# Second edge layer of a graph network: loop groups of 28 steps, with index tables read from main memory

**Trace summary.** The page is one execution under the profiler, slowest core; times in us unless marked ns, Lnnn a source line. Parts: engine busy times, 40 slices in busy tenths (PEclk is TensorE's granted clock), DMA queues, the critical chain, the costliest instruction groups (busy, mean ns, idle before and its releaser), DMA issues.

```text
span 3705.2 us, 68616 instructions
## 1 busy us (share of the span) xinstructions
PE 2631.7 (71%) x10746; PEld 1676.9 (45%) x10747; DVE 3179.8 (86%) x13486; ACT 2258.2 (61%) x6394; POOL 2447.7 (66%) x1733
## 2 busy tenths in 40 slices
PE   2665766667788888887677777777777774666766
PEld 1224655555565566565333333333333333545554
DVE  8998788888899998995699999999999995666566
ACT  3994333333333333333588888888888876777777
POOL 0004877767777777777577777777777765656665
PEclk9997888888999999999888888888888887999899
DMA  9602466666555555555344444444444436777776
GB/s 367 233 0 55 86 128 149 151 140 137 100 100 103 101 101 98 101 102 89 117 168 159 158 163 168 168 158 158 163 169 166 158 123 218 254 247 254 249 250 216
DMA packets 307277, 576.89 MB, mean 156 GB/s; under 512 B 32005, under 2 KB 187944, under 8 KB 307214
## 3 DMA queue, kind: packets, MB, share of 16 engines
q1 hardware_dynamic: 211598, 419.86, 32.8%
q0 software_dynamic: 95616, 156.31, 21.7%
HBM read 317.16 MB, written 258.88 MB: 155 GB/s over the span
## 4 chain that ended last, share of the span: by engine, by line
DVE 48%; issue 23%; PE 10%; DMA 9%; POOL 5%; DVEq 3%; ACT 1%; POOLq 1%; ACTq 0%; SPq 0%
DVE best L1162 7%; DVE zone_c L1169 6%; DVE w L1169 6%; DMA agg<-msg,sidx 4%; DVE zone_c L1196 4%; PE banks L1557 4%; DMA w<-hs,gidx 3%; DVE zone_c L1049 2%; PE banks L1459 2%; DVE zone_c L1053 2%; DVE zone_c L1051 2%; DVE zone_c L860 2%; POOL rows_in L655 2%; DVE zone_c L862 2%; DVE cross L949 2%
## 5 line engine op out<-in xcount | busy, mean ns | idle before, releaser
L1535 PE MATMUL banks<-w,hT 128*128 128x512 f32 x1568 | 822.7, 685 | 191.8 <-ACT hT L1313 191.8
L667 POOL DMA_INDIRECT agg<-msg,sidx x400 | 654.4, 1636 | 232.4 <-issue 105.6
L655 POOL DMA_INDIRECT rows_in<-in_x,gidx x400 | 430.6, 1076 | 435.0 <-DVE gidx L911 305.2
L1535 PEld LDWEIGHTS banks<-w,hT 128*128 128x128 f32 x1568 | 336.1, 220 | 623.3 <-issue 512.4
L1196 DVE SCALAR_TENSOR_TENSOR zone_c<-banks,rdeg,zone_c 128x256 f32 x784 | 379.3, 484 | 249.3 <-PE banks L1557 199.1
L1557 PE MATMUL banks<-w,zone_c 128*128 x1568 | 426.4, 426 | 218.2 <-DVE zone_c L1196 101.2
L734 POOL DMA_INDIRECT w<-hs,gidx x392 | 371.2, 947 | 232.0 <-issue 94.4
L1459 PE MATMUL banks<-w,hT 128*128 x1600 | 472.5, 422 | 19.4 <-issue 17.8
L1230 ACT COPY msg<-banks 128x256 f32<-128x256 f32 x400 | 148.0, 370 | 551.2 <-PE banks L1470 535.3
L1557 PEld LDWEIGHTS banks<-w,zone_c 128*128 128x128 f32 x1568 | 312.6, 210 | 332.5 <-issue 287.7
L1402 PE MATMUL banks<-pick,h 128*128 128x128 f32 x1600 | 291.3, 310 | 186.4 <-ACT h L1212 122.2
(11 more groups left out here) (236 smaller groups left out, 5805.1 us busy)
## 6 DMA issues: line engine op xcount, KB each, us to landing
out_rows<-zone_c SPq DMA_DIRECT2D x196, 512.0 KB, 2.7
agg<-bias SPq DMA_DIRECT2D x2, 25344.0 KB, 97.3
zone_c<-agg SPq DMA_DIRECT2D x98, 512.0 KB, 5.4
hs<-zone_c SPq DMA_DIRECT2D x98, 512.0 KB, 3.6
zone_c<-out_rows SPq DMA_DIRECT2D x98, 512.0 KB, 5.9
rows_in<-in_x SPq DMA_DIRECT2D x97, 512.0 KB, 4.6
keyrow<-key_rows SPq DMA_DIRECT2D x100, 320.0 KB, 3.8
zone_c<-bucket_rows SPq DMA_DIRECT2D x25, 512.0 KB
```

Source lines behind the costliest of these rows:

```text
L655: pool.indirect_dma_start(out=rows_in[p][:, j, :], out_offset=None, in_=x[:, :], in_offset=bass.IndirectOffsetOnAxis(ap=gidx[p][:, j:j + 1 ...
L667: pool.indirect_dma_start(out=agg[:, :], out_offset=bass.IndirectOffsetOnAxis(ap=sidx[p][:, j:j + 1], axis=0), in_=msg[p][:, j * D:(j + 1) ...
L1535: last = mm(bank[4 + j][:, :], hT[p][:, c, j * P:(j + 1) * P], w1[:, c, :], start=(c == 0), stop=(c == KC - 1))
```

**Old kernel.**

| quantity | value |
|---|---|
| median of 3 runs | 3713.74 us (3703.91 to 3719.71) |
| profiled execution, its time | 3706.93 us |
| its span in the profile | 3705.2 us |
| VectorE busy over the span | 3179.8 us (86%) |
| TensorE / ScalarE / GpSimd busy | 2631.7 / 2258.2 / 2447.7 us |
| VectorE busy from 3200 to 3400 us | 122.46 of 200 us |
| ScalarE / TensorE / GpSimd busy there | 153.90 / 136.48 / 121.39 us |
| DMA share there | 0.78 |

**Computes.**

```python
h = relu(layernorm(x));  x = x + relu(segment_sum(einsum(h, weight[r])[edge_type, dst], src) + bias)
h = relu(layernorm(x))
h_self, h_neigh = h @ W_self, h @ W_neigh
h_sparse = maxk(h_neigh, 32)                       # 50000 rows of 256
summed = segment_sum(h_sparse[src], dst, 50000)    # 50000 edges, sorted by dst
x = x + h_self + summed / maximum(deg, 1)[:, None]
```

**Modification.** The group grows from 16 to 28 steps, and the loop body holds two groups. Both tables are stored once in main memory, and the register loads read them there. VectorE's table has one word per step (256 times the block) in place of two, from which the ring offset and the block are worked out in registers (a remainder and a quotient). TensorE waits for gathered tiles once in 7 steps instead of once in 4. ScalarE does two Abs and then one Relu of twice the width, for two steps at a time, and its semaphores count pairs.

```diff
-GROUP = 16
-HALF_GROUP = 8
+GROUP = 28
+HALF_GROUP = 14
+FETCHED = 7
...
+    place_rows = nc.dram_tensor("place_rows", [1, STEPS1 // GROUP, GROUP], I32).ap()
+    fetch_rows = nc.dram_tensor("fetch_rows", [1, STEPS1 // GROUP, GROUP + GROUP // FETCHED], I32).ap()
...
+            sp.wait_ge(words_ready, 1)
+            sp.dma_start(place_rows[:, :, :], place[0:1, :, :]).then_inc(words_stored, 16)
+            sp.dma_start(fetch_rows[:, :, :], fetch[0:1, :, :]).then_inc(words_stored, 16)
             for k in range(YG):
                 load_y(k, k)
...
-            def add_steps(i):
+            def add_steps(i, half):
                 _, words = nc.values_load_multi_w_load_instructions(
-                    place[0:1, bass.ds(i, 1), :].rearrange("o g w -> o (g w)"), engines=[mybir.EngineType.DVE],
-                    min_val=0, max_val=(YR - 1) * D, skip_runtime_bounds_check_because=KNOWN_WORDS)
-                nodes = [nc.s_assert_within(w, 0, TILES - 1, skip_runtime_bounds_check_because=KNOWN_WORDS)
-                         for w in words[GROUP:]]
+                    place_rows[0:1, bass.ds(i * 2 + half, 1), :].rearrange("o g w -> o (g w)"),
+                    engines=[mybir.EngineType.DVE], min_val=0, max_val=TILES * D,
+                    skip_runtime_bounds_check_because=KNOWN_WORDS)
                 for k in range(GROUP):
-                    to, node = y_cols[:, bass.ds(words[k], D)], rdeg[:, bass.ds(nodes[k], 1)]
+                    s, at = i * (2 * GROUP) + (half * GROUP + k), half * GROUP + k
+                    at_row = nc.s_assert_within(words[k] % (YR * D), 0, (YR - 1) * D,
+                                                skip_runtime_bounds_check_because=KNOWN_WORDS)
+                    node = nc.s_assert_within(words[k] // D, 0, TILES - 1,
+                                              skip_runtime_bounds_check_because=KNOWN_WORDS)
+                    to = y_cols[:, bass.ds(at_row, D)]
                     if k % HALF_GROUP == 0:
-                        last = nc.s_assert_within(words[GROUP + k + HALF_GROUP - 1], 0, TILES - 1)
-                        dve.wait_ge(y_ready, last // B + 1)
-                    dve.wait_ge(steps1, i * GROUP + (k + 1))
-                    if k == 0:
-                        wait_from(dve, summed, i * GROUP, i, 1)
-                    else:
-                        mine = dve.lower_val(i * GROUP + k)
-                    ins = v.scalar_tensor_tensor(to, bank[k % 8][:, 0:D], node, to, ALU.mult, ALU.add)
-                    if k > 0:
+                        last = nc.s_assert_within(words[k + HALF_GROUP - 1], 0, (TILES - 1) * D)
+                        dve.wait_ge(y_ready, last // (B * D) + 1)
+                    dve.wait_ge(steps1, s + 1)
+                    mine = None if isinstance(s, int) and s == 0 else dve.lower_val(s)
+                    ins = v.scalar_tensor_tensor(to, bank[at % 8][:, 0:D], rdeg[:, bass.ds(node, 1)], to,
+                                                 ALU.mult, ALU.add)
+                    if mine is not None:
                         ins._wait_ge(summed, mine)
                     ins.then_inc(summed, 1)
-            add_steps(0)
-            with dve.Fori(1, STEPS1 // GROUP) as i:
-                add_steps(i)
+            dve.wait_ge(words_stored, 32)
+            for half in range(2):
+                add_steps(0, half)
+            with dve.Fori(1, STEPS1 // (2 * GROUP)) as i:
+                for half in range(2):
+                    add_steps(i, half)
...
+            def near_pair(q, k):
+
+                wait_from(act, hot1_done, q - NEARS + 1, q, NEARS)
+                for j in range(PAIR):
+                    last = nc.scalar.activation(near[:, k % NEARS, j * P:(j + 1) * P], iota_f[:, 0:P], ACT.Abs,
+                                                bias=minus_key[:, bass.ds(q * PAIR + j, 1)])
+                last.then_inc(near1, 1)
+
+            def hot_pair(q, k):
+                wait_from(act, steps1, q * PAIR + (PAIR - HOTS), q, HOTS // PAIR)
+                act.wait_ge(near1, q + 1)
+                nc.scalar.activation(hot1[:, k * PAIR:(k + 1) * PAIR, :].rearrange("p k c -> p (k c)"),
+                                     near[:, k % NEARS, :], ACT.Relu, bias=ones[:, 0:1], scale=-1.0
                                      ).then_inc(hot1_done, 1)
...
-            def merge_steps(i):
+            def merge_steps(i, half):
                 _, words = nc.values_load_multi_w_load_instructions(
-                    fetch[0:1, bass.ds(i, 1), :].rearrange("o g w -> o (g w)"), engines=[mybir.EngineType.PE],
-                    min_val=0, max_val=(RING - 1) * D,
+                    fetch_rows[0:1, bass.ds(i * 2 + half, 1), :].rearrange("o g w -> o (g w)"),
+                    engines=[mybir.EngineType.PE], min_val=0, max_val=(RING - 1) * D,
                     skip_runtime_bounds_check_because="the table holds ring offsets, bounded by the ring")
                 for k in range(GROUP):
-                    if k % (GROUP // QUARTERS) == 0:
-                        pe.wait_ge(arrived, nc.s_assert_within(words[GROUP + k // QUARTERS], 1, TILES + RING))
-                    pe.wait_ge(hot1_done, i * GROUP + (k + 1))
-                    if k >= 8:
-                        pe.wait_ge(summed, i * GROUP + (k - 7))
-                    else:
-                        wait_from(pe, summed, i * GROUP + (k - 7), i, 1)
-                    mm(bank[k % 8][:, 0:D], hot1[:, k % HOTS, :], ring_cols[:, bass.ds(words[k], D)],
+                    s, at = i * (2 * GROUP) + (half * GROUP + k), half * GROUP + k
+                    if k % FETCHED == 0:
+                        pe.wait_ge(arrived, nc.s_assert_within(words[GROUP + k // FETCHED], 1, TILES + RING))
+                    if k % PAIR == 0:
+                        pe.wait_ge(hot1_done, i * (2 * GROUP // PAIR) + (at // PAIR + 1))
+                    if not isinstance(s, int) or s >= 8:
+                        pe.wait_ge(summed, s - 7)
+                    mm(bank[at % 8][:, 0:D], hot1[:, at % HOTS, :], ring_cols[:, bass.ds(words[k], D)],
                        start=True, stop=True).then_inc(steps1, 1)
```

More of the change, by code:

```diff
@@ L347, in graph_layers @@
         w0_flat = w0[:, :, :, :].rearrange("p r c d -> p (r c d)")
-        path_i = view(w0_flat, 0, [2, STEPS1], I32)
-        place = view(zone_b, 0, [STEPS1 // GROUP, 2 * GROUP], I32)
-        fetch = view(zone_b, 2 * STEPS1, [STEPS1 // GROUP, GROUP + QUARTERS], I32)
+        path_i = view(w0_flat, 0, [1, STEPS1], I32)
+        place = view(zone_b, 0, [STEPS1 // GROUP, GROUP], I32)
+        fetch = view(zone_b, STEPS1, [STEPS1 // GROUP, GROUP + GROUP // FETCHED], I32)
         tile_last = sb("tile_last", [1, NB], I32)
@@ L355, in graph_layers @@
         ring = view(w0_flat, 0, [RING, D])
-        HOTS = 8
-        near = view(zone_c, 0, [4, P])
-        hot1 = view(zone_c, 4 * P, [HOTS, P])
+        HOTS, PAIR, NEARS = 8, 2, 4
+        near = view(zone_c, 0, [NEARS, PAIR * P])
+        hot1 = view(zone_c, NEARS * PAIR * P, [HOTS, P])
         YR = 32
         YG = YR // B
-        y = view(zone_c, 12 * P, [YR, D])
+        y = view(zone_c, (NEARS * PAIR + HOTS) * P, [YR, D])
         gidx1 = two("gidx1", [P, RING], I32)
@@ L449, in graph_layers @@
         tables_mm = sem("tables_mm")
+        words_ready = sem("words_ready")
+        words_stored = sem("words_stored")
         staged1 = sem("staged1")
@@ L1123, in grouped @@
                 return row.rearrange("o (g s) -> o g s", s=GROUP)
[L1125 to L1129, removed]
+            last_fetched = grouped(tile_of[0:1, :])[:, :, FETCHED - 1:GROUP:FETCHED]
+            v.tensor_scalar(fetch[0:1, :, GROUP:], last_fetched, float(TILES - 1), float(RING), ALU.min, ALU.add)
+            v.tensor_scalar(place[0:1, :, :], grouped(node_of[0:1, :]), float(D), None, ALU.mult)
+            link(v.tensor_copy(path_i[0:1, 0, :], tile_of[0:1, :]))
             link(v.tensor_scalar(path_i[0:1, 0, :], path_i[0:1, 0, :], RING - 1, None, ALU.bitwise_and))
-            link(v.tensor_scalar(path_i[0:1, 1, :], path_i[0:1, 1, :], YR - 1, None, ALU.bitwise_and))
-            v.tensor_scalar(fetch[0:1, :, 0:GROUP], grouped(path_i[0:1, 0, :]), float(D), None, ALU.mult)
-            link(v.tensor_scalar(place[0:1, :, 0:GROUP], grouped(path_i[0:1, 1, :]), float(D), None, ALU.mult))
+            link(v.tensor_scalar(fetch[0:1, :, 0:GROUP], grouped(path_i[0:1, 0, :]), float(D), None, ALU.mult))
             dve.wait_ge(tables_mm, 3)
@@ L1138, in _ @@
                                             ALU.subtract))
+            v.tensor_copy(tmp_f[:, 0:1], dst1[:, 0:1]).then_inc(words_ready, 1)
             steps = Steps(topk_own, 2 * (TOPK // 8) * 2)
@@ L1176, in _ @@
             node_over(dve)
-            KNOWN_WORDS = "the tables hold offsets of ring slots and row blocks that the path bounds by its length"
-            def add_steps(i):
```

(53 more changed lines are left out.)

**Predicted.** VectorE's table load with its adds was taken as the bound, GpSimd's gathers (545 us) as the second. The last stage would take 545 to 580 us, near 565, 64 us off 629: 3652 us, range 3600 to 3722.

**Outcome.** The kernel now needs 0.57% more time.

The changed kernel took 3734.12 us (median of 10 runs, 3720.69 to 3744.73) against 3713.18 us before: a ratio of 1.0057, 95% interval 1.0042 to 1.0073. It is 20.9 us slower. The prediction forecast 3652 us.

What follows compares the result with a forecast made beforehand.

Steps and rivals of the forecast that it cites:

- the second bound: Last stage, GpSimd: 371.2 us busy with gathers, 94.4 of issue and 78.9 of gather waits, 545 us in all.
- What bounds the kernel before: Last stage: VectorE's 16 adds (8.28 us) and its own table load (gap about 3.95 us) set each group's period.
- The price of a word from main memory: VectorE's table load: no row showed this cost; at SBUF's 0.11 us per word the stage would take 503 us.
- its dearer case: VectorE's load at 0.2 us per word from main memory: about 20.3 us per group, 570 us for the stage.
- the step that failed: TensorE's gap of 2.63 us read as loading 20 words; no period given for its changed load.
- a slope: Between VectorE's gap for 32 words and TensorE's for 20: 0.11 us per word from SBUF.
- Storing the tables: Start of the last stage: adds a few us, mostly under the first gathers.
- The remainder and the quotient: VectorE's adds: might lengthen each add's issue, part of the slower case of 24 us per group.
- ScalarE's work on two steps at a time: Last stage, ScalarE: pairing saves work that isn't the bound; no size given.
- The strongest way to the other side: VectorE: words at 0.3 us or more and longer add issue; stage 670 us, kernel about 3755; slower given 0.14.

**Why the prediction was wrong.**

**The main cause, outright.** Reading TensorE's words from main memory made its load per group 7.64 us (a pointer load of 1.67 us and 32 words in 5.97 us) in place of 2.05 us for 20 words from SBUF. TensorE can be only 8 steps ahead of VectorE, 8 x 0.517 = 4.1 us of adds. A load of 2 us hides under that; one of 7.6 us doesn't, and TensorE became the engine that sets the period. The kernel got 0.57% slower. With TensorE's table alone put back into SBUF the kernel took 3708.5 us instead of 3734.1, and was 0.24% faster than before; with VectorE's alone put back it took 3733.5 us, a few us better at most; with both it took 3700.0 us. So of the 82 us between the forecast of 3652 and the measured 3734, 34 belong to the place of the tables; the other 48 stayed, and belong to the second bound below.

**What bounds the kernel before: right.** The prediction said that VectorE's adds (8.28 us for 16) and its own register load (a gap of 3.95 us) set the period. The trace shows that load by its name, 3.32 us at the median, and within VectorE's gap. With half the gathers left out of the kernel before, the stage fell only from 612.4 to 603.9 us, 12.3 us per group. One reading was off: the 629 us of the stage include 15.8 us of idle time ahead of the first add, so a group took 12.5 us and not 12.8.

**The price of a word from main memory: nearly right for the words, and the load as a whole missed.** The prediction took 0.2 us per word as its dearer case, without a row for it (28 x 0.517 + 28 x 0.2 + 0.4 is 20.5 us per group, where it wrote 20.3). Measured: 4.38 / 28 = 0.16 us on VectorE, 5.97 / 32 = 0.19 us on TensorE, against 0.07 to 0.10 us from SBUF. The Trainium skill, "Runtime: NRT & Kernel Launch", section "Instruction fetch mechanics", gives about 200 ns per register for loads from main memory; this case's trace comes near it, with 156 ns on VectorE and 186 ns on TensorE. What was missing in the sum is the pointer load of 1.6 us ahead of each load whose address is worked out in the loop. With it VectorE pays 0.214 us per step, against 0.207 before: half the words, and nothing won.

**TensorE's load: the step that failed.** The prediction gave a period only to VectorE and to GpSimd. It read TensorE's gap of 2.63 us as a load of 20 words and used it for a slope, but never put the changed load of 32 words against the lead of 8 steps. At its own dearer price, 32 x 0.2 + 0.4 = 6.8 us, it was already longer than 4.1 us. In the changed kernel TensorE stood still for 7.2 to 9.2 us ahead of 23 of the 28 groups and, where the timeline shows a whole group, then needed 15.0 to 15.2 us for 28 steps. The period was 629.6 / 28 = 22.5 us on average, 0.80 us per step, against 612.4 / 784 = 0.78 before.

**The clock added to it.** The granted clock from 3110 to 3600 us was 0.92 before and 0.81 after. The windows show where (the stretch and its length in us; busy time and instructions of PE, PEld, DVE, ACT and POOL; granted clock; DMA share; GB/s): two stretches behind TensorE's gap of 8.48 us in the changed kernel, and one behind a gap of 2.63 us in the kernel before.

```profile
3308.40:3313.40 5.00, 5.00 (x12) 4.01 (x13) 1.99 (x5) 2.21 (x6) 1.40 (x3) 0.50 0.09 30
3315.40:3323.50 8.10, 8.10 (x38) 6.85 (x37) 7.41 (x16) 8.10 (x26) 5.09 (x7) 1.00 0.96 301
```

```profile
3213.90:3216.00 2.10, 2.10 (x5) 1.74 (x6) 0.00 (x0) 0.72 (x3) 0.98 (x2) 0.50 1.03 376
```

In the first stretch, at the lower level of 1.2 GHz, TensorE makes six steps, 0.85 us apart; at 2.4 GHz 16 matmuls, 8 steps, took 3.71 us, 0.46 us per step. Six steps at 0.85 instead of 0.46 us are an estimated 2.3 us of a period of some 23. The kernel before paid a part of this too, behind its shorter gaps. The Trainium skill, "TensorE: Matmul & The Clock Gate", section "Part 1: The HAM clock gate (the "warmup" mystery)", says that the default state is throttled and that activity releases the throttle; the trace agrees, with 0.50 right behind the gap and 1.00 in the later stretch. How much of the period is the clock's alone was not measured.

**The second bound: seen, and sized wrongly.** The prediction put the gathers' floor at 545 us of the stage, GpSimd's busy time with its issue and landing waits (371.2 + 94.4 + 78.9). It left out a third wait of the kernel before, for TensorE to free slots of the ring of gathered tiles, and gave no reason:

```profile
POOL w L734 <- PE banks L1557: 57.8, 61, 3.8
```

With it the sum is 602 us, nearly the whole stage. Such a wait can be an effect of TensorE's pace and need not stay, but here most of it did. With both tables in SBUF, where the loads were short (2.14 and 2.63 us), the stage still took 605 us from VectorE's first add to its last, TensorE waited 141.7 us for arrivals, and GpSimd 45.7 us for TensorE to free ring slots. GpSimd's busy time of 371 us with its three waits there (102.4, 79.6 and 45.7) is 599 us. With every second gather left out of that kernel the time fell by 77 us to 3623.2. So the gathers as they are arranged hold the stage near 600 us, about where VectorE's load held it before, and with both tables in SBUF the win was 17 us where the prediction counted on 64. It is not settled what makes that pace: GpSimd's 1.25 us per gather (392 of them are 490 us, not enough alone), the landing, the ring with its slots freed four at a time, or TensorE's wait for the tiles of 7 steps at once, in place of 4, which came with the change. Leaving gathers out eases all of them; a deeper ring or a wait every 4 steps was not tried.

**The small terms.** Storing the tables was forecast as a few us at the stage's start, mostly hidden, and the start cost 5.5 us: from GpSimd's first instruction to VectorE's first add it was 15.8 us against 10.3, and TensorE's first load, issued behind the store of the tables while the first gathers and block loads ran, is the longest of all, 12.08 us; it ends at 3100.4, and the first product begins at 3100.96. The remainder and the quotient, worked out in registers for each add, cost nothing that shows: 14 adds take 7.24 us, 0.517 us each, as before. ScalarE's work on two steps at a time was rightly held to be off the bound: with single steps the kernel took 3739.7 us, ratio 1.0059 against 1.0057. The strongest way to the other side named a load of 0.3 us or more per word on VectorE, and 3755 us; the slower side came, by TensorE instead.

**What to carry to other kernels.**

Where two engines run in step and each stops to load registers, put every engine's load against the lead that the buffers give it, not only the load of the engine that sets the pace today: a load longer than the lead moves the bound to the other engine. Look for the register loads in the trace by source line before costing them, as a gap that they fill can be put down to another engine's count; and count one load more for each table in main memory that is addressed at run time. And before a big gain is booked on one bound, look for the next: an engine whose busy time, issue and waits together already fill the stage is as near as the first.

**What the runs showed of the hardware.**

- A register load from main memory at an address worked out in the loop comes as two loads: the pointer in 1.6 to 1.7 us, then the words at 0.16 us (VectorE) and 0.19 us (TensorE) each. The same words from SBUF: 2.14 us for 32 and 2.63 us for 28 with both tables there (2.98 us for 32 with TensorE's alone), with no pointer load.
- Loads from main memory spread widely: 28 of one kind went from 4.0 to 12.1 us on TensorE, the longest being the first, with the gathers and block loads just started. From SBUF 32 words went from 2.13 to 4.04 us.
- Behind a stop of 8.48 us TensorE's granted clock was 0.50 for 5 us of products; behind one of 2.63 us it was 0.50 as well, for at least 2.1 us.
